# Four-layer graph network on one core: one-hot ramps read from PSUM, 125-lane transfers split in two, two loads and a clearing moved

### What is the reference?

```python
src, dst = edges                       # E = 53125 edges, N = 3125 nodes, D = 128
h = relu(layernorm(x))                 # layer 0: message MLP
m = relu(concat([h[src], edge_attr]) @ W1 + b1) @ W2 + b2
x = x + relu(concat([h, segment_sum(m, dst)]) @ U1 + c1) @ U2 + c2
h = relu(layernorm(x))                 # layer 1: GCN with symmetric degree weights, elu, two norms
x = x + norms(elu(segment_sum((h @ W)[row] * norm, col) + b))
h = relu(layernorm(x))                 # layer 2: three hops over relations
res = h; y = h
for _ in range(3):
    y = segment_sum(y[dst] * rel[edge_type], src) / max(count, 1)
    y = y / max(norm2(y), 1e-12); res = res + y
x = x + res
h = relu(layernorm(x))                 # layer 3: attention over the edges of each node, 8 heads
x = x + segment_softmax_attention(h, src, dst) @ out_w.T + out_b
```

### What does the change do?

- The two ramps are copied into PSUM bank 7 at the start of every pass but scores, and the one-hot comparisons read them there. The prefix sum's second operand becomes a zero in PSUM, broadcast.
- Each transfer of 125 lanes is issued as two, of 112 and 13 lanes.
- `lines` is loaded in update1 instead of at the start of hop0.
- In end0 and end1 ScalarE clears `acc` in two halves, where GpSimd cleared it in one piece; X is added after the split in parts instead of before it (in update1 too).
- In layer0 ScalarE copies the edges' metadata straight to `dmeta`, where VectorE copied it from `mslot`.

```diff
+    EVEN = 112
+    def move(queue, out, in_, landed):
+        for lanes in (slice(0, EVEN), slice(EVEN, WN)):
+            queue.dma_start(out[lanes], in_[lanes]).then_inc(landed, 16)
...
-                        sp.dma_start(keys[:, i, :], a.rearrange("(p j) -> p j", p=WN)).then_inc(loaded, 16)
-                    sp.dma_start(wts[:, :], eweight.rearrange("(p j) -> p j", p=WN)).then_inc(loaded, 16)
+                        move(sp, keys[:, i, :], a.rearrange("(p j) -> p j", p=WN), loaded)
+                    move(sp, wts[:, :], eweight.rearrange("(p j) -> p j", p=WN), loaded)
...
-                            sp.dma_start(rowbuf[:, lo:lo + n, 0:A], at[:, bass.ds(c * RING + lo, n), :]).then_inc(attr_in[h], 16)
+                            move(sp, rowbuf[:, lo:lo + n, 0:A], at[:, bass.ds(c * RING + lo, n), :], attr_in[h])
...
+                    floor_at = bank(7, WN, 1)
+                    link(v.memset(floor_at, 0.0))
...
-                        link(v.tensor_tensor_scan(cum[:, :], flat, flat, 0.0, ALU.add, ALU.max))
+                        link(v.tensor_tensor_scan(cum[:, :], flat, floor_at.broadcast_to([WN, NW * EJ]), 0.0, ALU.add, ALU.max))
...
-                                sp.dma_start(o, a).then_inc(stored, 16)
-                        sp.wait_ge(stored, 16 * len(moves) * (NW // BATCH))
+                                move(sp, o, a, stored)
+                        sp.wait_ge(stored, 32 * len(moves) * (NW // BATCH))
...
+                ramp, ramp1 = (iota, iota1) if kind == "score" else (bank(7, P, P), bank(7, P, P, P))
...
-                        if kind == "rel" and first:
-                            sp.dma_start(lines[:, :], ends_line.rearrange("r e -> (r e)").partition_broadcast(WN)).then_inc(lines_in, 16)
-                            sp.wait_ge(lines_in, 16)
...
-                            m = rows[:, p, :, A:ROW] if kind == "mlp" else meta[:, tile(g, p), :]
-                            act.copy(mslot[:, p, :, :], m).then_inc(meta_ready, 1)
+                            if kind == "mlp":
+                                act.copy(dmeta[:, tile(g, p), :], rows[:, p, :, A:ROW]).then_inc(meta_ready, 1)
+                            else:
+                                act.copy(mslot[:, p, :, :], meta[:, tile(g, p), :]).then_inc(meta_ready, 1)
...
+                        if kind != "score":
+                            v.tensor_copy(ramp, iota[:, :]).then_inc(ramps_made, 1)
+                            v.tensor_copy(ramp1, iota1[:, :]).then_inc(ramps_made, 1)
+                            dve.wait_ge(ramps_made, 2)
...
-                            if first:
-                                dve.wait_ge(lines_in, 16)
...
-                            if kind == "mlp":
-                                v.tensor_copy(dmeta[:, tile(g, p), :], mslot[:, p, :, :])
-                            last = v.tensor_tensor((Sb if kind == "score" else S)[:, p, :, :], iota1[:, 0:WN].unsqueeze(1).broadcast_to([P, PART, WN]),
-                                                   dl(p).unsqueeze(2).broadcast_to([P, PART, WN]), ALU.is_equal)
+                            last = v.tensor_tensor((Sb if kind == "score" else S)[:, p, :, :], ramp1[:, 0:WN].unsqueeze(1).broadcast_to([P, PART, WN]),
+                                                   (dmeta[:, tile(g, p), 1] if kind == "mlp" else dl(p)).unsqueeze(2).broadcast_to([P, PART, WN]),
+                                                   ALU.is_equal)
                             if kind == "rel":
                                 last = v.tensor_tensor(toh[:, p, :, :].rearrange("e k (c r) -> e k c r", c=3),
-                                                       iota[:, 0:32].unsqueeze(1).unsqueeze(1).broadcast_to([P, PART, 3, 32]),
+                                                       ramp[:, 0:32].unsqueeze(1).unsqueeze(1).broadcast_to([P, PART, 3, 32]),
...
-                            v.tensor_tensor(lt[:, p % 2, :, :], iota[:, :].unsqueeze(1).broadcast_to([P, PART, P]),
+                            v.tensor_tensor(lt[:, p % 2, :, :], ramp.unsqueeze(1).broadcast_to([P, PART, P]),
...
                     layernorm_relu(dve, link, squared, rooted, 3, 1, done)
-                    dve.wait_ge(done, 2)
+                    subtract_parts(dve, H, aux, done, rounded, subtracted)
                     v.tensor_tensor(X[:, :, :], X[:, :, :], H[:, :, :], ALU.add)
-                    subtract_parts(dve, H, aux, done, rounded, subtracted)
...
                 def _(sp):
+                    move(sp, lines[:, :], ends_line.rearrange("r e -> (r e)").partition_broadcast(WN), lines_in)
+                    sp.wait_ge(lines_in, 32)
                     for i, h in enumerate(HALVES):
                         sp.wait_ge(done, i + 1)
-                        sp.dma_start(by_table(tab_x0)[:, h, :], H[:, h, :]).then_inc(stored, 16)
-                    sp.wait_ge(stored, 32)
+                        move(sp, by_table(tab_x0)[:, h, :], H[:, h, :], stored)
+                    sp.wait_ge(stored, 64)
...
-                        dve.wait_ge(done, 2)
-                        v.tensor_tensor(X[:, :, :], X[:, :, :], aux[:, :, :], ALU.add)
                         if not last_hop:
                             subtract_parts(dve, aux, H, done, rounded, subtracted)
+                        else:
+                            dve.wait_ge(done, 2)
+                        v.tensor_tensor(X[:, :, :], X[:, :, :], aux[:, :, :], ALU.add)
...
                         squares(act, squared, rooted)
+                        if not last_hop:
+                            act.wait_ge(acc_read, 1)
+                            act.memzero(acc[:, 0, :])
                         root(act, squared, rooted, 1)
                         if not last_hop:
                             round_parts(act, aux, H, done, rounded, subtracted)
-
-                    @block.gpsimd
-                    def _(pool):
-                        if not last_hop:
-                            pool.wait_ge(acc_read, 1)
-                            pool.memset(acc[:, :, :], 0.0)
+                            act.memzero(acc[:, 1, :])
...
-                                sp.dma_start(by_table(table_out)[:, h, :], aux[:, h, :]).then_inc(stored, 16)
-                            sp.wait_ge(stored, 32)
+                                move(sp, by_table(table_out)[:, h, :], aux[:, h, :], stored)
+                            sp.wait_ge(stored, 64)
```

More of the change, by code:

```diff
@@ L235, in _ @@
                     for i, a in enumerate((dst, src, etype)):
-                        sp.dma_start(keys[:, i, :], a.rearrange("(p j) -> p j", p=WN)).then_inc(loaded, 16)
-                    sp.dma_start(wts[:, :], eweight.rearrange("(p j) -> p j", p=WN)).then_inc(loaded, 16)
+                        move(sp, keys[:, i, :], a.rearrange("(p j) -> p j", p=WN), loaded)
+                    move(sp, wts[:, :], eweight.rearrange("(p j) -> p j", p=WN), loaded)
                     z = zeros[:, :].unsqueeze(1).broadcast_to([P, T // ZT, ZT * ROW])
                     sp.dma_start(dst_rows.rearrange("(l g t) c -> l g (t c)", l=P, t=ZT), z).then_inc(zeroed, 16)
-                    plain = [(X[:, :, :], by_window(x_in)), (W1a[:, :], W1[0:D, :]), (W1b[:, :], W1[D:D + A, :]),
+                    plain = [(X[0:EVEN, :, :], by_window(x_in)[0:EVEN]), (X[EVEN:WN, :, :], by_window(x_in)[EVEN:WN]), (W1a[:, :], W1[0:D, :]), (W1b[:, :], W1[D:D + A, :]),
                              (raw[:, 4, :], W2), (U1a[:, :], U1[0:D, :]), (U1b[:, :], U1[D:2 * D, :]), (U2s[:, :], U2),
@@ L307, in send @@
                             pool.sem_inc(staged_seen, 1)
-                            pool.wait_ge(attr_in[h], c * 16 + 16)
+                            pool.wait_ge(attr_in[h], c * 32 + 32)
                             pool.sem_inc(staged_seen, 1)
@@ L344, in _ @@
                         if k == 1:
-                            pe.wait_ge(weights_in, 16 * 24)
+                            pe.wait_ge(weights_in, 16 * 25)
                             for i in range(3):
@@ L387, in _ @@
                     dve.wait_ge(const_made, 9)
-                    dve.wait_ge(loaded, 64)
+                    dve.wait_ge(loaded, 128)
+                    floor_at = bank(7, WN, 1)
+                    link(v.memset(floor_at, 0.0))
                     link(v.tensor_copy(meta[:, :, 2], wts[:, :]))
@@ L491, in _ @@
                     v.tensor_scalar(lane_diag[:, :], ident[:, :], lane[:, 0:1], None, ALU.mult)
-                    dve.wait_ge(weights_in, 16 * 24)
+                    dve.wait_ge(weights_in, 16 * 25)
                     hi_, rest = relpart[:, 0, :], relpart[:, 1, :]
@@ L654, in edge_pass @@
                 slot = sb("slot", [P, PARTS, PART], I32)
-                mslot = sb("mslot", [P, PARTS, PART, MW])
+                mslot = sb("mslot", [P, PARTS, PART, MW]) if kind != "mlp" else None
                 if kind != "score":
@@ L668, in edge_pass @@
```

(8 more changed lines are left out.)

### What does the profiler show before the change?

One profiled execution on the slowest core, in us unless ns is written; L12 is line 12 of the kernel. 1 busy time (PEld: TensorE's weight loads), 2 busy tenths in 40 slices (PEclk: granted clock), 3 DMA queues, 4 the chain that ended last, 5 costly groups with the idle time before them and its releaser, 6 DMA issues. The chain is left out here.

```text
span 4865.2 us, 126450 instructions
## 1 busy us (share of the span) xinstructions
PE 3550.7 (73%) x30677; PEld 2914.0 (60%) x30678; DVE 3459.2 (71%) x11649; ACT 1303.2 (27%) x6391; POOL 3161.6 (65%) x3325
## 2 busy tenths in 40 slices
PE   0477104999995787853999699987999478886686
PEld 0111003777764555533999599986999357775675
DVE  9999203555544766667999799989999667676676
ACT  0000002333322433321222222222222122221564
POOL 2877774777631777742777577775777277775564
PEclk9999655555556555556999799998999655555787
DMA  5122222232220111121111211121111255555232
GB/s 165 37 46 44 46 44 54 76 75 74 73 36 24 51 50 51 50 25 47 51 51 51 46 51 51 51 49 48 52 51 51 36 145 152 154 153 112 85 95 71
DMA packets 314993, 325.54 MB, mean 67 GB/s; under 512 B 120186, under 2 KB 262437, under 8 KB 314799
## 3 DMA queue, kind: packets, MB, share of 16 engines
q0 software_dynamic: 105584, 203.98, 18.1%
q1 hardware_dynamic: 209340, 120.76, 8.8%
HBM read 252.62 MB, written 71.43 MB: 67 GB/s over the span
## 5 line engine op out<-in xcount | busy, mean ns | idle before, releaser
L755 POOL DMA_INDIRECT hop_gbuf<-table,hop_slot x1122 | 1098.1, 979 | 506.0 <-issue 303.0
L755 POOL DMA_INDIRECT layer_gbuf<-table,layer_slot x880 | 866.1, 984 | 494.2 <-issue 262.8
L952 PE MATMUL PS<-held,hop_nodes 125*128 125x128 bf16 x14850 | 929.6, 220 | 21.3 <-DVE hop_nodes L1133 21.3
L1195 DVE TENSOR_TENSOR acc<-PS,acc 125x129 f32 (+3 forms) x2640 | 650.1, 285 | 399.5 <-PE PS L1025 218.2
L952 PEld LDWEIGHTS PS<-held,hop_nodes 125*128 125x128 bf16 x14850 | 882.8, 98 | 31.5 <-DVE hop_nodes L1133 22.5
L311 POOL DMA_INDIRECT dst_rows<-places_rowbuf,places_placebuf x425 | 540.4, 1272 | 221.2 <-issue 219.7
L755 POOL DMA_INDIRECT scores_gbuf<-tab_kv,scores_slot x440 | 430.5, 978 | 231.2 <-issue 122.9
L1025 PE MATMUL PS<-layer_hm,layer_S 128*125 128x130 f32 (+1 forms) x1760 | 532.3, 457 | 36.9 <-DVE acc L1195 25.8
L842 ACT COPY hop_lt<-PS 96x256 bf16<-96x256 bf16 x660 | 243.4, 369 | 1063.2 <-PE PS L969 1030.6
L1025 PE MATMUL PS<-hop_hm,hop_S 128*125 128x129 f32 x2640 | 452.6, 295 | 73.6 <-DVE acc L1195 65.3
L1133 DVE TENSOR_SCALAR hop_nodes<-lines,node_id 125x384 bf16 (+1 forms) x1650 | 468.8, 336 | 32.6 <-DMA lines<-ends_line 20.7
(11 more groups left out here) (347 smaller groups left out, 6488.8 us busy)
## 6 DMA issues: line engine op xcount, KB each, us to landing
edge_v<-scores_gbuf SPq DMA_DIRECT2D x220, 128.0 KB, 2.6
attend_gbuf<-edge_v SPq DMA_DIRECT2D x220, 128.0 KB
hop_gbuf<-table,hop_slot POOLq DMA_INDIRECT x1122
dst_rows<-places_zeros SPq DMA_DIRECT2D x1, 14960.0 KB, 52.2
layer_rows<-dst_rows SPq DMA_DIRECT2D x220, 68.0 KB, 1.9
layer_gbuf<-table,layer_slot POOLq DMA_INDIRECT x880
scores_gbuf<-tab_kv,scores_slot POOLq DMA_INDIRECT x440
places_rowbuf<-in_edge_attr_dram SPq DMA_DIRECT2D x25, 281.2 KB
```

The source lines that it names most:

```text
L755: pool.indirect_dma_start(out=gbuf[:, p, k, :], out_offset=None, in_=table, in_offset=bass.IndirectOffsetOnAxis(ap=slot[:, p, k:k + 1], ax ...
L952: last = nc.tensor.matmul(local_at[:, b * P:(b + 1) * P], nodes[:, p, i, b * P:(b + 1) * P], held3[:, w0 + i, c, :], start=False, stop=(w0 ...
L1195: v.tensor_tensor(a, summed_at(p, WIDTH)[:, k, :], a, ALU.add).then_inc(added, 1)
```

### How fast was the old version?

| what | value |
|---|---|
| time, median of 3 runs | 4862.52 us (4859.08 to 4873.5) |
| profiled execution: its own time, its span | 4866.92 us, 4865.2 us |
| busy: PE, DVE, POOL, ACT | 73%, 71%, 65%, 27% |
| VectorE's wait for the four loads of keys and weights, at the start | 6.43 us |
| store of zeros to `dst_rows`, 128 lanes, 14960.0 KB: from issue to landing | 52.2 us |
| load of `lines`, 125 lanes | 2062.5 KB |
| waits for the last store of a product stage: rows0 and rows1 together, qkv, output | 8.4, 6.7, 5.4 us |
| one-hot of a part in a hop, and in attend | 405 ns, 456 ns |

### What was expected?

The prediction took VectorE to bound the three hops, with short chains setting the time between passes. Its terms, 21 + 10.6 + 5 + 8 + 4 + 3 - 2, gave about 50 us, so 4813 us, between 4788 and 4838.

### Did it help?

The kernel now needs 2.4% less time.

| | before | after |
|---|---|---|
| median, us | 4861.1 (4859.08 to 4873.5, 4 runs) | 4745.85 (4738.49 to 4747.1, 4 runs) |
| ratio, 95% interval | | 0.9755 [0.9735, 0.9774] |
| span of the profiled execution, us | 4865.2 | 4736.8 |

The kernel is 115 us faster; the prediction's sum was about 50 us.

What follows compares the result with a forecast made beforehand.

Steps and rivals of the forecast that it cites:

- VectorE bounds the three hops: In the three hops, the largest stretch touched: VectorE computes nearly all the time and the other engines wait for its buffers.
- should be neutral: One-hot comparisons reading ramps from PSUM: 250 columns from two SBUF operands took 405 ns, 256 with one from PSUM 412.
- The load of the line: Marks' line loaded in update1, where the sync engine idles, instead of at hop0's start: a wait of about 21 us goes.
- update1's quicker store: Table store at update1, one of three such stages: a quicker store gains only some 1.6 us at each, 5 in all.
- GpSimd's clearing of 5.77 us: At a hop's end: ScalarE's clearing fits beside VectorE's reductions, taking 5.3 us off each of two ends, 10.6 in all.
- The stores of the hops' tables: Waited for until 11.9 us after issue, but VectorE ends only some 1.6 us earlier, so a quicker store gains about that.
- about 293: Transfer speed in GB/s of the 128-lane zeros; 112 lanes were expected to move near it, the 125-lane line at about 100.
- the four product stages: Their last stores, 20.5 us of waiting together, should lose about 8 us through the split of 125 lanes.
- Filling the ramps: Copying the ramps into PSUM costs about 2 us over five passes.
- The feared loss: Hops' 1320 operations reading a ramp from PSUM, each 60 ns longer: 79 us more, time about 4892 us; slower given 0.03.
- Attend: The comparison takes 456 ns there beside GpSimd's arithmetic; with ramps in PSUM perhaps 3 us come back.

### Why was the prediction half of the gain?

**The main cause.** Some 60 us or more of the 115 came from a part of the change that was forecast as neutral: operands of VectorE moved from SBUF to PSUM. In the hops and the scan VectorE's operations took as long as before (one-hot of a hop 405 and 404 ns, scan 22.29 us both times). GpSimd's became shorter, because a VectorE operation that reads both inputs from SBUF held GpSimd's indirect DMAs (gathers and scatters) back, and GpSimd sets the pace of the scatter, of layer1 and of the hops. With these operands in PSUM and nothing else of the change, the old kernel went from 4861.9 to 4801.8 us. With the ramps alone put back into SBUF, the new kernel lost 60 us; with the scan's operand alone put back, 24 us. Those two losses add up to more than the old kernel's gain of 60; the single times of one kernel lie up to 14 us apart, so the size is known only roughly, as 60 to 84 us.

**The step that failed first: "VectorE bounds the three hops."** From it followed that only the time of VectorE's own operations counts there. On the page before, VectorE has mostly nines in the hops and GpSimd sevens. But each gather of 0.95 us is followed by 0.30 us before the next, which counts as idle: a GpSimd that issues gathers without a break shows 0.95 / 1.25 = 76%. A row of sevens was an engine at its limit. Ten parts of a hop have 17 gathers, so 17 x 1.25 = 21.3 us, and ten parts took 21.6 to 21.8 us (median) before and 21.3 to 21.4 after. In layer1 it is 20 gathers, 25.0 us, against 26.0 before and 24.96 after. The two sums could have been made from the old profile.

**The second step that failed: ramps in PSUM "should be neutral".** The sum had nothing for them but the cost of filling. The durations behind it were right: 405 ns before, 404 after. The step judged an operation by its own time alone, and not by what it does to another engine. In layer1 the gathers' mean fell from 992 to 944 ns, and the pass took 545.1 us instead of 565.8; the three hops went from 1419.2 to 1394.8 us. In layer0 the gathers fell just as much, from 976 to 943 ns, and the pass kept its 592.0 us: there GpSimd does not set the pace.

**The scan was left out of the sum.** The second operand of the prefix sum also moved to PSUM, and the forecast had no term for it. The scan's duration did not change (22.29 us), but before, one scatter hung under it for 22.67 us instead of 1.19; after, none did. The scatters follow one another to the end of their stage, so that this one delay was paid in full: 668.4 us became 646.0. A second delay of this kind stayed: under 25 operations in a row that read two operands from SBUF (14.4 us in all), one scatter took 11.70 us before and 11.14 after.

The page "SBUF — State Buffer" of the Trainium skill (section "Who interferes with whom") says that a VectorE instruction with two SBUF inputs contends with a GpSimd instruction that reads SBUF, and that one with at most one such input, outside some faster modes, does not. The traces here agree: the scatter stood for 22.67 us under a scan with two SBUF inputs and took 1.19 us under a reduction of 18.97 us with one. The same section reports that a probe saw no DMA stalled by `tensor_tensor`; for the indirect DMAs here the measurement decides, and they are held: gathers that started during such a comparison in layer1 took 1.06 and 1.07 us instead of 0.94.

**What was right.** The load of the line moved to an idle stretch gave 22.2 us together with update1's quicker store (22.6 forecast). GpSimd's clearing of 5.77 us no longer holds a clamp of 25 columns, which fell from 5.82 to 0.18 us; with the quicker store the two ends of a hop gained 7.7 and 7.9 us (6.9 each forecast). The split of 125 lanes in 112 and 13 was worth 24 us by the run that took it back alone. The stores of the hops' tables waited 3.7 us instead of 11.9, but in the old kernel VectorE ended only 1.6 us before the store had landed, so that most of this was hidden, as forecast. During such a store the DMA engines moved 335 GB/s; the forecast had taken about 293.

**One term was too small.** The stretches with the four product stages gained 15.3 us, and 8 were forecast; their last stores account for 13.6 (20.5 us of waiting became 6.9), and with the split alone taken back these stretches lost 15.6 us. Filling the ramps was put at 2 us over five passes; there are six, at 0.49 us each, so 2.9 us.

The page "DMA: Bandwidth & Descriptors" of the Trainium skill (section "Why a DMA increments its semaphore by 16 and not by 1") says that a transfer is spread over the largest number of engines, up to 16, that divides the outer sizes of both its sides; by that rule we estimate 5 for 125 lanes and 16 for 112. The traces agree: during the store of a hop's table the 16 engines were busy to a share of 0.31 (5 of 16) with 125 lanes and of 0.98 with the split, and the waits of 11.9 us became 3.6 to 3.7.

**The feared loss did not come.** A loss of 79 us was feared if each operation that reads a ramp from PSUM took 60 ns longer. The comparison did not become longer (404 against 405 ns).

**What stays open.** Attend gained 4.4 us (3 forecast), but the ramps are not shown to be the reason: with only the scan's operand put back, and the ramps still in PSUM, it took 297.4 us, as in the old kernel (297.3). With the ramps back in SBUF it took 308.2. TensorE's mean granted clock in attend was 0.79 in the trace with 308.2 us, 0.82 in the old kernel's and 0.85 in the changed one's (292.9); what made it differ is not shown. With the PSUM operands alone, the stretch from the last hop to attend took 722.6 us instead of 715.0. The 440 gathers of the scores pass in it took 991 ns on average instead of 978, 5.7 us in all; why is not shown.

### What carries over to other kernels?

Before naming an engine as the bound of a loop, multiply the number of its instructions in one turn by the distance between their starts, and compare that with the turn; here an engine that shows 76% busy had no time left. Where GpSimd issues indirect DMAs back to back, look at which VectorE operations read two operands from SBUF at that moment. Here a constant operand moved to PSUM left VectorE's comparison at 404 ns (405 before), cost 0.49 us of filling in each pass, and freed GpSimd. One long operation of that kind, the scan of 22.29 us, cost 22.5 us at once. Two such places are left in the changed kernel: the 25 operations in a row under which a scatter took 11.14 us, and the scores pass, whose comparisons still read the ramp from SBUF and whose gathers averaged 975 ns, though half of them took 946 or less. No run shows what a change there would gain.

### What did the runs show of the hardware that was not expected?

- One indirect DMA on GpSimd stood for 22.67 us under a VectorE scan of 22.29 us with two SBUF inputs, twice (in the old kernel and with that operand put back). With one input from PSUM the scan took the same 22.29 us and the scatters under it 1.18 to 1.19 us each.
- A row of 25 short operations with two SBUF inputs (0.58 us each, 14.4 us in all) held one scatter past its end in the same way: 11.70 us in the old kernel, 11.14 in the changed one. Two scatters that started earlier in the row passed in 1.19 to 1.49 us.
- GpSimd's own arithmetic in attend became quicker as well: the product of 128x256 went from 703 to 620 ns, and VectorE's comparison beside it from 456 to 410 ns. With the ramps put back into SBUF they took 710 and 452 ns.
